# Entmax weights as one ScalarE pass, the fourth stage's clip on GpSimd

### Which function is being tuned?

```python
def entmax15(x):
    x = (x - jnp.max(x, -1, keepdims=True)) / 2.0
    ...                                   # tau_star: the tau for which the weights sum to 1
    return jnp.square(jnp.clip(x - tau_star, 0.0, None))
...
for _ in range(NUM_STEPS):                # 3 steps, 8 heads, 1024 queries, 512 keys
    scores = jnp.einsum('bhsd,hnd->bhsn', xi, K) * beta
    w = entmax15(scores)
    xi = jnp.einsum('bhsn,hnd->bhsd', w, V)
```

### Which lines change?

The weights become one Relu with bias on ScalarE, in place, where the fourth step's Relu stood. The fourth step's tiles are raised to tau by GpSimd, in one pass, into the ring of the first two steps, which grows from six to ten buffers (the ring of four is gone). As a tile raised to tau is not lowered by it, the fourth step's means have to be lowered on VectorE: one small operation more; and tau itself, not its negative, is needed: another one. The late program has twelve operations instead of ten, and its spacing among the large ones changes.

```diff
@@ -51,8 +51,7 @@
 LATE = (3, 4)
 W = 2 * QT
 
-RING = 4
-POOL_RING = 6
+POOL_RING = 10
 HUGE = 3e38
 
 START = 0.88
@@ -64,7 +63,7 @@
 EARLY_HEAD = 6
 EARLY_AFTER = (1, 1, 1, 1, 1, 1)
 TAIL_AFTER = (2, 1, 1, 2)
-LATE_AFTER = (1, 1, 1, 2, 2, 1, 1, 1)
+LATE_AFTER = (1, 1, 1, 1, 2, 2, 1, 1, 1, 1)
 QPROJ = 14
 OPROJ = 6
 
@@ -98,9 +97,8 @@
 
 EVENTS = {
     "scores": lambda g: QT * active(g, 0),
-    "pool": lambda g: QT * (active(g, 1) + active(g, 2)),
+    "pool": lambda g: QT * (active(g, 1) + active(g, 2) + active(g, 4)),
     "sum": lambda g: QT * active(g, 3),
-    "clip": lambda g: QT * active(g, 4),
     "start": lambda g: 1 * active(g, 0),
     "early": lambda g: 1 * any(active(g, j) for j in EARLY),
     "late": lambda g: 1 * any(active(g, j) for j in LATE),
...
@@ -646,10 +643,11 @@
                 counts = [(semaphore, count)]
                 if n + QT > POOL_RING:
                     counts.append((pooled_used, before("pool", g, trip, n - before("pool", g) + QT - POOL_RING)))
-                wait_for(j - 1, *counts)
+                wait_for(min(j, 3) - 1, *counts)
+                bound = tau4[:, g % 2, :] if j == 4 else tau[:, g % 2, j - 1, :]
                 for t in range(QT):
                     pool.tensor_scalar(pooled[:, (n + t) % POOL_RING, :], X[:, (g - j) % H, t, :], HUGE,
-                                       tau[:, g % 2, j - 1, t:t + 1], ALU.min, ALU.max).then_inc(pooled_done, 1)
+                                       bound[:, t:t + 1], ALU.min, ALU.max).then_inc(pooled_done, 1)
 
             def slot(g, trip):
                 n = before("pool", g)
@@ -658,17 +656,9 @@
                     n += QT
                 if active(g, 2):
                     raise_to(g, trip, 2, n, early_steps, early(g - 1, trip))
-                if not active(g, WEIGHTS):
-                    return
-                c = (g - WEIGHTS) % H
-                wait_for(2, (late_steps, late(g - 1, trip)))
-                for t in range(QT):
-                    pool.tensor_scalar(X[:, c, t, :], X[:, c, t, :], ntau[:, g % 2, 2, t:t + 1], 1.0,
-                                       ALU.add, ALU.mult).then_inc(weights_added, 1)
-                wait_for(3, (weights_added, before("weights", g, trip, QT)))
-                for t in range(QT):
-                    pool.tensor_scalar(X[:, c, t, :], X[:, c, t, :], HUGE, 0.0, ALU.min, ALU.max)\
-                        .then_inc(weights_done, 1)
+                    n += QT
+                if active(g, 4):
+                    raise_to(g, trip, 4, n, late_steps, late(g - 1, trip))
 
             run_slots(nc.gpsimd, slot)
             context.share_max(pool)
@@ -794,13 +784,10 @@
 
         @block.scalar
         def _(act):
-            def clip(g, trip, t):
-
-                n = before("clip", g) + t
-                if n >= RING:
-                    act.wait_ge(clip_used, before("clip", g, trip, t - RING + 1))
-                nc.scalar.activation(clipped[:, n % RING, :], X[:, (g - 4) % H, t, :], ACT.Relu,
-                                     bias=ntau[:, g % 2, 1, t:t + 1]).then_inc(clip_done, 1)
+            def weigh(g, trip, t):
+
+                part = X[:, (g - WEIGHTS) % H, t, :]
+                nc.scalar.activation(part, part, ACT.Relu, bias=ntau[:, g % 2, 2, t:t + 1]).then_inc(weights_done, 1)
 
             def sum_first(g, trip, t):
 
@@ -863,10 +850,10 @@
                     sum_second(g, trip, 0)
                     sum_first(g, trip, 1)
                     sum_second(g, trip, 1)
-                if active(g, 4):
+                if active(g, WEIGHTS):
                     act.wait_ge(late_steps, late(g - 1, trip))
                     for t in range(QT):
-                        clip(g, trip, t)
+                        weigh(g, trip, t)
                 if active(g, 3):
                     sum_first(g, trip, 2)
                 if EVENTS["early"](g):
@@ -923,7 +910,7 @@
                     return mean, now.unsqueeze(2).to_broadcast([P, W, 2])
 
                 def lower_means():
-                    vec.wait_ge(pooled_used, before("pool", g + 1, trip))
+                    vec.wait_ge(pooled_used, before("pool", g, trip, QT * (active(g, 1) + active(g, 2))))
                     return vec.tensor_tensor(early_means[:, :, :], *lowered(), ALU.subtract)
 
                 def lower_again():
@@ -984,21 +971,27 @@
                 def after(k):
                     vec.wait_ge(late_steps, late(g, trip, k))
 
-                def copy_means():
-                    if before("clip", g + 1):
-                        vec.wait_ge(clip_used, before("clip", g + 1, trip))
-                    return vec.tensor_copy(late_means[:, :, :], mean)
+                def lowered():
+                    return mean, ntau[:, g % 2, 1, :].unsqueeze(2).to_broadcast([P, QT, 2])
+
+                def lower_means():
+                    vec.wait_ge(pooled_used, before("pool", g + 1, trip))
+                    return vec.tensor_tensor(late_means[:, :, :], *lowered(), ALU.add)
+
+                def lower_again():
+                    after(1)
+                    return vec.tensor_tensor(mean, *lowered(), ALU.add)
 
                 def square_means():
-                    after(1)
+                    after(2)
                     return vec.tensor_tensor(late_squares[:, :, :], mean, late_means[:, :, :], ALU.mult)
 
                 def add_deviations():
-                    after(2)
+                    after(3)
                     return vec.scalar_tensor_tensor(m2, late_squares[:, :, :], float(HALF), m2, ALU.mult, ALU.add)
 
                 def add_halves():
-                    after(3)
+                    after(4)
                     return vec.tensor_reduce(late_sums[:, g % 2, QT:W, :], halves(late_stats), AX.X, ALU.add)
 
                 def same_units():
@@ -1008,7 +1001,7 @@
                     return vec.tensor_scalar(own, own, 1.0 / HALF, None, ALU.mult)
 
                 def denominator():
-                    after(5)
+                    after(6)
                     vec.wait_ge(rooted, late_roots(g, trip))
                     return vec.scalar_tensor_tensor(den[:, :], root_l, 1.0, total, ALU.add, ALU.mult)
 
@@ -1016,22 +1009,26 @@
                     return vec.scalar_tensor_tensor(num, F, -1.0, root_l, ALU.add, ALU.mult)
 
                 def invert():
-                    after(6)
+                    after(7)
                     return vec.reciprocal(den[:, :], den[:, :])
 
                 def divide():
-                    after(8)
+                    after(9)
                     return vec.scalar_tensor_tensor(num, num, 1.0 / HALF, den[:, :], ALU.mult, ALU.mult)
 
                 def move():
-                    after(9)
+                    after(10)
                     if before("weights", g):
 
                         vec.wait_ge(weights_done, before("weights", g, trip))
                     return vec.tensor_tensor(new, old, num, ALU.subtract)
 
-                return [copy_means, square_means, add_deviations, add_halves, same_units, denominator, numerator, invert, divide,
-                        move]
+                def fourth_tau():
+                    after(11)
+                    return vec.tensor_scalar(tau4[:, (g + 1) % 2, :], ntau[:, (g + 1) % 2, 1, :], -1.0, None, ALU.mult)
+
+                return [lower_means, lower_again, square_means, add_deviations, add_halves, same_units, denominator,
+                        numerator, invert, divide, move, fourth_tau]
 
             def take_scores(g, trip, t):
 
@@ -1041,9 +1038,11 @@
                 vec.tensor_scalar(X[:, g % H, t, :], score_ps[:, t % 2, :], 1.0, None, ALU.mult, ALU.max,
                                   accum_out=zmax[:, t:t + 1]).then_inc(scores_taken, 1)
 
-            def take_clipped(g, trip, t):
-                vec.wait_ge(clip_done, before("clip", g, trip, t + 1))
-                vec.bn_stats(late_stats[:, t, :], clipped[:, (before("clip", g) + t) % RING, :]).then_inc(clip_used, 1)
+            def take_last(g, trip, t):
+                k = QT * (active(g, 1) + active(g, 2)) + t
+                vec.wait_ge(pooled_done, before("pool", g, trip, k + 1))
+                vec.bn_stats(late_stats[:, t, :], pooled[:, (before("pool", g) + k) % POOL_RING, :])\
+                    .then_inc(pooled_used, 1)
 
             def take_pooled(g, trip, j, t, k):
                 vec.wait_ge(pooled_done, before("pool", g, trip, k + 1))
@@ -1091,7 +1090,7 @@
                 small(closing, len(closing), late_steps)
                 head = early_program(g, trip)[:EARLY_HEAD] if EVENTS["early"](g) else []
                 main = [lambda t=t: take_scores(g, trip, t) for t in range(FIRST_SCORES, QT) if active(g, 0)]
-                main += [lambda t=t: take_clipped(g, trip, t) for t in range(QT) if active(g, 4)]
+                main += [lambda t=t: take_last(g, trip, t) for t in range(QT) if active(g, 4)]
                 if active(g, 0):
```

(9 more changed lines are left out.)

### Where does the old version spend its time?

One profiled execution on the slowest core, in us unless ns is written; L12 is line 12 of the kernel. 1 busy time (PEld: TensorE's weight loads), 2 busy tenths in 40 slices (PEclk: granted clock), 3 DMA queues, 4 the chain that ended last, 5 costly groups with the idle time before them and its releaser, 6 DMA issues. The chain is left out here.

```text
span 1717.0 us, 21607 instructions
## 1 busy us (share of the span) xinstructions
PE 1410.3 (82%) x4964; PEld 666.6 (39%) x4984; DVE 1584.9 (92%) x4697; ACT 1280.1 (75%) x2808; POOL 1119.0 (65%) x1956
## 2 busy tenths in 40 slices
PE   6788889999999999999999999988684042038998
PEld 3533334444554444455444445433341022013443
DVE  4679999999999999999999999999748989999887
ACT  2328999999999999999999999999843322435664
POOL 0048999999999999999999999999730600020000
PEclk9999999999999999999999999999887575558999
DMA  7201000000001000000000000100203003000001
GB/s 257 98 25 50 1 1 1 1 1 2 24 1 50 1 1 1 25 1 19 32 1 1 1 1 1 50 1 1 80 36 154 0 19 118 0 0 7 25 30 37
DMA packets 20920, 49.56 MB, mean 29 GB/s; under 512 B 3776, under 2 KB 6336, under 8 KB 18368
## 3 DMA queue, kind: packets, MB, share of 16 engines
q1 hardware_dynamic: 16576, 45.62, 7.2%
q10 hardware_dynamic: 4224, 2.66, 0.6%
HBM read 36.72 MB, written 11.53 MB: 28 GB/s over the span
## 5 line engine op out<-in xcount | busy, mean ns | idle before, releaser
L651 POOL TENSOR_SCALAR a_pooled<-X,a_tau 128x512 f32<-128x512 f32 x768 | 518.3, 690 | 0.0
L1050 DVE BATCH_NORM_STATS2 a_state<-a_pooled 128x6 f32<-128x512 f32 x768 | 501.1, 679 | 1.0 <-POOL a_pooled L651 1.0
L745 PE MATMUL a_score_ps<-kT,xi 128*128 128x512 f32 x768 | 392.8, 616 | 29.5 <-DVE X L1041 22.7
L756 PE MATMUL a_value_ps<-a_wT,v 128*128 128x512 f32 x768 | 361.3, 609 | 0.0
L688 PE MATMUL a_turn_ps<-a_ident,X 128*128 128x128 f32 x1536 | 245.3, 285 | 51.6 <-POOL X L670 16.9
L811 ACT ACTIVATE a_summed<-X,a_ntau 128x512 f32<-128x512 f32 x384 | 274.4, 715 | 5.3 <-DVE a_ntau L970 2.1
L1046 DVE BATCH_NORM_STATS2 a_state<-a_clipped 128x6 f32<-128x512 f32 x384 | 263.2, 693 | 12.2 <-ACT a_clipped L802 12.2
L1041 DVE TENSOR_SCALAR_CACHE_REDUCE X<-a_score_ps 128x512 f32<-128x512 f32 x384 | 258.9, 674 | 9.9 <-PE a_score_ps L745 9.9
L666 POOL TENSOR_SCALAR X<-X,a_ntau 128x512 f32<-128x512 f32 x384 | 259.5, 693 | 8.5
L688 PEld LDWEIGHTS a_turn_ps<-a_ident,X 128*128 128x128 f32 x1536 | 175.7, 143 | 203.9 <-issue 74.5
L816 ACT ACTIVATE a_summed<-a_summed 128x512 f32<-128x512 f32 x384 | 239.8, 625 | 6.2
(11 more groups left out here) (200 smaller groups left out, 1849.2 us busy)
## 6 DMA issues: line engine op xcount, KB each, us to landing
raw<-in_L_ffn_W_dram SPq DMA_DIRECT2D x8, 1024.0 KB, 5.2
X<-in_x_dram SPq DMA_DIRECT2D x4, 1024.0 KB, 18.6
scratch_zT<-p_zT SPq DMA_DIRECT2D x4, 1024.0 KB, 4.5
a_zq<-scratch_zT SPq DMA_DIRECT2D x4, 1024.0 KB, 4.8
a_x<-in_x_dram SPq DMA_DIRECT2D x4, 1024.0 KB, 5.3
X<-in_ctx_dram SPq DMA_DIRECT2D x1, 4096.0 KB, 13.9
out_dram<-f_result SPq DMA_DIRECT2D x16, 256.0 KB, 2.0
scratch_x<-a_x SPq DMA_DIRECT2D x3, 1024.0 KB, 3.8
```

The source lines that it names most:

```text
L651: pool.tensor_scalar(pooled[:, (n + t) % POOL_RING, :], X[:, (g - j) % H, t, :], HUGE, tau[:, g % 2, j - 1, t:t + 1], ALU.min, ALU.max).th ...
L745: pe.matmul(score_ps[:, t % 2, :], xi[:, c, t * P:(t + 1) * P], kT[:, c, :], start=True, stop=True).then_inc(scores_done, 1)
L756: last = pe.matmul(value_ps[:, 0, :], v[:, n, c * HD:(c + 1) * HD], wT[:, n, :], start=n == 0, stop=n == NC - 1)
L1050: vec.bn_stats(early_stats[:, (j - 1) * QT + t, :], pooled[:, (before("pool", g) + k) % POOL_RING, :])\
```

### How fast was the old version?

| what | value |
|---|---|
| median of 3 runs | 1721.37 us (1717.85 to 1722.59) |
| profiled execution | 1718.88 us, span 1717.0 us |
| busy: PE, DVE, ACT, POOL | 1410.3, 1584.9, 1280.1, 1119.0 us |
| GpSimd, raise to tau (L651) x768 | 518.3 us, mean 690 ns |
| GpSimd, weights, two passes (L666, L670) x384 each | 259.5 and 225.9 us |
| ScalarE, fourth step's Relu (L802) x384 | 244.3 us, mean 707 ns |
| VectorE, `bn_stats` of the pooled (L1050) x768 and the clipped tiles (L1046) x384 | 501.1 and 263.2 us |

### Faster or slower?

Run time went up by 1.5%.

The changed kernel takes 1746.55 us (median of four, 1746.51 to 1748.49) against 1721.98 us before: ratio 1.0152, 95% interval 1.0133 to 1.017. It is slower by 24.6 us; the profiled execution's span grew from 1717.0 to 1744.7 us.

What follows compares the result with a forecast made beforehand. The prediction took VectorE to bound the attention stage and summed 14 (small operations) + 16 (start_tau) - 15 (gap operation) - 3 (drain) = +12 us, 1733 us; it predicted 1732 us, range 1700 to 1756.

Steps and rivals of the forecast that it cites:

- the interference with GpSimd: Attention stage: VectorE's gap operation and start_tau seem to wait for the end of GpSimd's tile; 15 us back, 16 us lost.
- VectorE bounds the stage, and GpSimd's relief buys nothing directly: Attention stage: VectorE busy 398.86 of 400 us, so GpSimd's two in-place passes for one pass buy nothing directly.
- Two small operations, 12 to 15 us: VectorE, attention stage: two more small operations in each of some 96 slots cost 12 to 15 us.
- The gap operation's wait falls, 15 us back: VectorE's L955 still falls into a GpSimd pass, stalling about 0.25 us instead of 0.46: 10 to 20 us back.
- start_tau falls inside the fourth-stage pass and stalls by 0.3 us, at a little over one half: VectorE's L1056 waits inside GpSimd's pass, costing some 30 us; chance a little over one half, hence about 16 us.
- its four passes a swap: ScalarE, attention stage: it only swaps four Relu passes for four others; no cost in the sum.
- The drain, in which the last chains run out, gains 3 us: End of the attention stage: one ScalarE pass replaces two on GpSimd, gaining perhaps 3 us.

### Why was the prediction wrong?

What was forecast was 1732 us, slower, with 1700 to 1756 us as the range. The time, 1746.55 us, lies inside it, on the side that was forecast, but the loss is 24.6 us, more than twice the 10.6 us that the forecast meant.

**The step that failed.** The forecast weighed the interference with GpSimd at two small VectorE operations only. A third one, same_units, stood in the sum at nothing, and it cost 10.9 us; ScalarE's late quarter root stood at nothing too and cost 3.9 us of waiting by itself. The other errors are smaller or cancel: 5.8 us more back at the gap operation, 4.4 us more at start_tau, a drain that gained nothing instead of 3 us.

**The main cause.** VectorE is the bound of the attention stage, and three of its small operations wait while GpSimd works on a tile: start_tau, which sets a new chain's first tau, same_units, which scales the third step's sums, and the gap operation, which subtracts the quarter root from the root in the first two steps. The change moved GpSimd's passes and the operations against each other: start_tau waits in nearly every slot (20.4 us more over the stage), same_units too (10.9 us more), the gap operation in fewer slots (20.8 us less). That leaves 10.5 us; the two added operations cost 12.4 us, and the quarter root that ScalarE now delivers late 3.9 us, which makes 26.8 of the 27.3 us by which the stage grew. With the three operations rewritten so that each has an input in PSUM, and all else of the change in place, the kernel took 1713.87 us: 32.7 us less than the changed kernel, and less than the kernel before, which itself waits 35.7 us there.

- **VectorE bounds the stage, and GpSimd's relief buys nothing directly.** The bound is right by the profile: from 400 to 800 us VectorE was busy for 397.53 of 400 us while GpSimd fell to 278.65. But this busy time holds VectorE's waits for GpSimd, so indirectly the relief did buy: with the two small operations alone, and GpSimd's old work, the kernel took 1811.44 us.
- **Two small operations, 12 to 15 us.** Right: 12.4 us by the distances of their starts in the changed kernel.
- **The gap operation's wait falls, 15 us back.** Right in sign, and near in size: 20.8 us. It came about another way than forecast, though. The forecast had a shorter wait, 0.25 us, in every slot; the trace has next to none in most slots (median duration 168 ns) and some 0.4 us in 37 of 91. The forecast also subtracted medians; by the time between starts the wait before was 0.38 us, not 0.46.
- **start_tau falls inside the fourth-stage pass and stalls by 0.3 us, at a little over one half.** The mechanism was right, and so was the duration, 435 against 155 ns. But the operation that follows starts only 0.21 us later than before, so that a stall in every slot costs 20.4 us and not some 30. That the weighted 16 us came near is luck: too high a price, halved. The reason that start_tau had not waited before is not that it can't, but that GpSimd stood between two passes there: in the slot at 810 us it starts at 810.05 us, as one pass ends, and the next pass begins at 810.42 us.
- **Left out: same_units.** It is of start_tau's form, SBUF to SBUF with `tensor_scalar`, and the diff moves it from beside the operation that starts GpSimd's second pass to behind one large operation more. There it took 280 ns in the median instead of 152. That is 10.9 us by the starts, the largest error of the sum. The kernel's time follows only in part: with start_tau rewritten the kernel took 1735.21 us, with same_units rewritten as well 1730.76, as the wait for the quarter root grew by 4.0 us.
- **Left out: ScalarE.** The forecast called its four passes a swap. They are, but the extra operation delays the sums that it waits for, 66.4 us of waiting instead of 32.5 between 200 and 1100 us. In the slots in which ScalarE also copies a query head VectorE then waits for it and misses the gap between GpSimd's tiles: 12.46 us instead of 11.86. With the changed kernel's old small operations put back behind the same large ones as before this is gone, both kinds of slot take 12.01 us, and the kernel 1733.13 us.
- **The drain, in which the last chains run out, gains 3 us.** Wrong: from the last start_tau to the next stage it was 60.2 us before and 60.3 us after.

The Trainium skill, page "SBUF — State Buffer", section "SBUF: two separate sides", says that VectorE and GpSimd share a pair of SBUF ports as an exclusive lock for a whole instruction, which a VectorE operation in a two-port mode needs, or one with two SBUF inputs beside a GpSimd instruction that reads SBUF. The runs agree: the gap operation has two SBUF inputs, took up to 0.62 us in the changed kernel, and never over 172 ns once one of them lay in PSUM. The page "VectorE: DVE Perf Modes", section "What auto-detection actually checks", has such a mode taken by an operation with a single source where source and destination are in SBUF and their outermost dimensions are both even or equal. The tensors of start_tau and same_units are of that form, 128x4 values from SBUF to SBUF, and both lost their wait when they were written as another instruction with a second input in PSUM. That it is this mode and not another property of the form no run here separates; a reciprocal of 128x8 values from SBUF to SBUF took 0.18 us inside a GpSimd tile and did not wait.

What stays open: in which slots the gap operation just slips between two tiles is a matter of less than 0.1 us, and the sums above account for it after the fact only. With the two small operations alone, added to the kernel before, the stage grew by 87 us, of which 63 are waiting for GpSimd, 20 the two operations and 5 the lowering of the first two steps' means; why the first added operation and this lowering take 0.16 us there was not followed.

### What carries over to other kernels?

Where VectorE is the bound and GpSimd works beside it, list VectorE's small operations whose tensor operands all lie in SBUF, compare the shortest and the median duration of each, since a wait hides inside the record and counts as busy, and look where GpSimd's passes fall on each: an operation that never waited may only have stood in a gap. Shifting either engine's program trades one such wait for another; one input in PSUM (for two of the three with another instruction) took the waits away, here for 33 us of 1747. And an operation added to a chain also delays the engines that wait for the chain's middle: count the large operations between its start and each release.

### What did the runs show of the hardware?

- A `tensor_scalar` of 128x4 values from SBUF to SBUF took 0.15 us in the median between GpSimd's passes, and 0.28 to 0.58 us, by line and kernel, inside a pass over 128x512 tiles; a `scalar_tensor_tensor` with one PSUM input at the same place took 0.14 to 0.16 us. A `reciprocal` from SBUF to SBUF that started with 0.42 us of GpSimd's tile left took 0.18 us: it didn't wait. This rests on that one, as the others came near a tile's end.
- The wait ends at the end of a tile, not of the pass of four: never more than about 0.55 us over the unhindered time, with tiles 0.67 us apart. In the changed kernel the gap operation of 806.29 us got through in 0.17 us while the last tile's record still ran to 806.45, so the release comes somewhat ahead of the end of the record.
